# One row tile for both kinds of score, row parts on two row groups, and a running maximum in the first stripe of two layers

## The edit

`s_row` and `r1` become one row tile S1 = (1 - slope) * s, in `rows[:, S % 2, 0]`; R2 is slope * s minus the maximum. `score` is now max(S1, -(1 - slope) * t) + R2, and `relu` reads the same S1. The row parts (three bf16 parts of each value) lie at partitions 0 and 32, one half of the 1024 rows each, so the matmuls that read them take 3 or 9 partitions of one row group in place of 128. Of the tiles of a stripe 40 are scored by ScalarE in place of 37 (in the last stripe of all none in place of 3).

In the first stripe of layers 1 and 2 (`two_part`), tiles 0 to 55 use a maximum over the first 56 tiles, and tiles 56 to 63 the maximum over all. The accumulator is taken out at tile 56 ("early turn"), and multiplied by the exponential of the difference of both maxima before the rest is added. The last stripe of the layer before is finished inside this stripe, and the tiles run on from one layer into the next. `x_aug` is filled block by block. VectorE issues the score of a slot ahead of the maxima, and the maxima are spread in another way (`AHEAD` = 9).

```diff
     def by_relu(k):
         L, s, u = k // KT, k % KT // TS, k % TS
-        if L == 0:
+        if L == 0 or L == LAYERS - 1 and s == NS - 1:
             return False
-        if L == 2 and s == NS - 1:
-            return u < 3
-        return u < 3 or (u % 3 != 0 and u < 55)
+        return u % 8 not in (2, 5, 7)
...
+    def two_part(S):
+        return S >= NS and S % NS == 0
...
     def row_maxima_at(L, s, u):
         S = NS * L + s
         if s == NS - 1:
-            return [(S + 1, u - LATE)] if L < LAYERS - 1 and 0 <= u - LATE < TS - SB else []
+            if L == LAYERS - 1:
+                return []
+            if u >= TS - AHEAD:
+                return [(S + 2, u - TS + AHEAD)]
+            return [(S + 1, n) for n in range(SPLIT) if 6 + n * 7 // 8 == u]
         if L == 0:
             n = TS * s + u + AHEAD0
             return [(n // TS, n % TS)] if n < KT else []
-        return [(S + 1, n) for n in range(TS * u // MAX_TILES, min(TS, TS * (u + 1) // MAX_TILES))]
+        if u >= TS - AHEAD:
+            return [(S + 2, u - TS + AHEAD)] if s < NS - 2 else []
+        if s > 0:
+            return [(S + 1, u + AHEAD)]
+        first = [(S + 1, n) for n in range(AHEAD, 53)] + [(S, n) for n in range(SPLIT, TS)]
+        jobs = first + [(S + 1, n) for n in range(53, TS)]
+        return [job for i, job in enumerate(jobs) if i * (TS - AHEAD) // len(jobs) == u]
...
-                act.activation(z(k), s_row[:, :], ACT.Relu, bias=tb_col[:, lp, jb:jb + 1]).then_inc(relu_score, 1)
+                act.activation(z(k), rows[:, S % 2, 0, :], ACT.Relu, bias=tb_col[:, lp, jb:jb + 1]).then_inc(relu_score, 1)
...
-                dve.scalar_tensor_tensor(out=z(k), in0=r2, scalar=tb_col[:, lp, jb:jb + 1], in1=r1,
-                                         op0=ALU.subtract, op1=ALU.max).then_inc(max_score, 1)
+                dve.scalar_tensor_tensor(out=z(k), in0=rows[:, S % 2, 0, :], scalar=nb_col[:, lp, jb:jb + 1],
+                                         in1=rows[:, v % 2, 1, :], op0=ALU.max, op1=ALU.add).then_inc(max_score, 1)
...
+            def rescale_sums(S):
+                dve.wait_ge(fill_copied, fill_no[("early turn", S, 1)] + 1)
+                dve.wait_ge(rescale_done, S // NS)
+                then(dve.tensor_tensor(acc_sb[:, :, :], acc_sb[:, :, :], wide(e_small[:, 7, :], FA), ALU.mult))
+
+            def add_turned(S, h):
+                part = acc_sb[:, SB // 2 * h:SB // 2 * h + SB // 2, :]
+                dve.wait_ge(fill_done, fill_no[("turn", S, h)] + 1)
+                dve.tensor_tensor(part, misc[:, 0:SB // 2 * FA].rearrange("p (b f) -> p b f", b=SB // 2), part, ALU.add)\
+                   .then_inc(fill_copied, 1)
...
             for L in range(LAYERS):
-                if L > 0:
-                    S = NS * L
-                    for i in range(12):
-                        finish_rows(S - 1, i)
...
-                    for n in range(TS - SB, TS):
-                        row_maximum(S, n)
-                    rows_maximum(S)
...
                 if by_relu(k):
                     pe.wait_ge(relu_score, relus_to[k])
                     for h in range(2):
-                        pe.matmul(into[:, BANK * h:BANK * h + BANK], sel[:, 0, :], rows_sb[:, BANK * h:BANK * h + BANK],
+                        group = slice(low[h], low[h] + PARTS)
+                        pe.matmul(into[:, BANK * h:BANK * h + BANK], sel[group, 0, :], rows_sb[group, version_of(k) % 2, :],
                                   start=False, stop=False, skip_group_check=True)
...
             def add(k):
                 L, S, jb = k // KT, k // TS, k % TS
-                if jb == 0:
-                    pe.wait_ge(acc_copied, S)
-                    if L > 0:
-                        pe.wait_ge(aug_done, L)
+                fresh = jb == 0 or two_part(S) and jb == SPLIT
+                if fresh:
+                    pe.wait_ge(acc_copied, version_of(k))
+                if two_part(S) and jb % SB == 0:
+                    pe.wait_ge(aug_done, NS * (L - 1) + jb // SB + 1)
```

More of the change, by code:

```diff
@@ L29 @@
 AHEAD0 = 71
-MAX_TILES = 54
-LATE = 8
+AHEAD = 9
+SPLIT = 56
 LEAD = 2
@@ L80, in build, with version, version_of @@
         maxes_to.append((maxes_to[-1] if k else 0) + (not by_relu(k)))
[L83 to L91, removed]
+    def two_part(S):
+        return S >= NS and S % NS == 0
+    def version(S, early=False):
+        L = S // NS
+        return S if L == 0 else S + L - (1 if two_part(S) and early else 0)
+    def version_of(k):
+        return version(k // TS, k % TS < SPLIT)
+    TURN_AT = (1, 3)
+    EARLY_TURN_AT = (58, 63)
+    PARTS_AT = 57
+    S1_AT0, R2_AT0 = (58, 59), (60, 61)
+    S1_AT, R2_AT = (59, 60), (61, 62)
+    LATE_PARTS_AT, LATE_R2_AT = 48, (49, 51)
+    HSUM_FROM = 38
+    EMPTY_AT, EMPTY_AT_FIRST = (44, 45), (59, 60)
+    COLUMNS_AT = 31
+    LAST_TROW_AT = {33: 0, 35: 1, 36: 2}
+    ELU_AT, SQUARE_AT = 9, 17
     def trow_at(u):
-        at = {3: 0, 5: 1, 6: 2}
-        return (u // SB, at[u % SB]) if u % SB in at and u // SB < NS - 1 else None
+        c = u // (SB - 1)
+        at = {0: 0, 2: 1, 4 if c == 0 else 3: 2}
+        return (c, at[u % (SB - 1)]) if c < NS - 1 and u % (SB - 1) in at else None
     fill_no = {("hsum", 0): 0}
@@ L100, in count_fill @@
         fill_no[name] = len(fill_no)
[L102 to L106, removed]
     count_fill(("parts", 0))
-    count_rows(0)
+    for name in ("s1", "r2"):
+        for h in range(2):
+            count_fill((name, 0, h))
     for L in range(LAYERS):
-        if L > 0:
[L112 to L119, removed]
         for s in range(NS):
@@ L122, in build @@
             for u in range(TS):
-                if s > 0 and u in TURN_AT[L]:
-                    count_fill(("turn", S - 1, TURN_AT[L].index(u)))
-                if L > 0 and s == 0:
+                if S > 0 and u in TURN_AT:
+                    count_fill(("turn", S - 1, TURN_AT.index(u)))
+                if s == NS - 1 and L < LAYERS - 1 and trow_at(u):
+                    count_fill(("trow", L + 1) + trow_at(u))
+                if two_part(S):
+                    if u in LAST_TROW_AT:
+                        count_fill(("trow", L, NS - 1, LAST_TROW_AT[u]))
@@ L142, in build @@
-                if s == NS - 1 and L < LAYERS - 1 and trow_at(u):
-                    count_fill(("trow", L + 1) + trow_at(u))
+                    if u == LATE_PARTS_AT:
+                        count_fill(("parts", version(S)))
+                    if u in LATE_R2_AT:
+                        count_fill(("r2", version(S), LATE_R2_AT.index(u)))
+                if S < NS * LAYERS - 1:
+                    s1_at, r2_at = (S1_AT0, R2_AT0) if S < NS - 1 else (S1_AT, R2_AT)
+                    if u == PARTS_AT:
+                        count_fill(("parts", version(S + 1, True)))
+                    if u in s1_at:
+                        count_fill(("s1", S + 1, s1_at.index(u)))
+                    if u in r2_at:
+                        count_fill(("r2", version(S + 1, True), r2_at.index(u)))
@@ L144, in build @@
+                if two_part(S) and u in EARLY_TURN_AT:
+                    count_fill(("early turn", S, EARLY_TURN_AT.index(u)))
     for h in range(2):
         count_fill(("turn", NS * LAYERS - 1, h))
-    def max_no(S, n):
-        return TS * S + n + 1
     def row_maxima_at(L, s, u):
@@ L157, in row_maxima_at @@
             return [(n // TS, n % TS)] if n < KT else []
-        return [(S + 1, n) for n in range(TS * u // MAX_TILES, min(TS, TS * (u + 1) // MAX_TILES))]
+        if u >= TS - AHEAD:
[5 more added lines that the diff above has]
+        return [job for i, job in enumerate(jobs) if i * (TS - AHEAD) // len(jobs) == u]
+    max_no = {}
+    for n in range(AHEAD0):
+        max_no[(n // TS, n % TS)] = len(max_no) + 1
+    for k in range(LAYERS * KT):
+        for job in row_maxima_at(k // KT, k % KT // TS, k % TS):
+            max_no[job] = len(max_no) + 1
     ctx = ExitStack()
@@ L422, in power, with x_to_sums @@
                 pool.tensor_tensor(e_small[:, 5, :], e_small[:, 4, :], half[:, :], ALU.pow).then_inc(pow_done, 1)
-            for L in range(LAYERS):
-                if L > 0:
-                    S = NS * L
[L427 to L433, removed]
+            def x_to_sums(L, c):
+                blocks = slice(SB * c, SB * c + SB)
+                pool.wait_ge(pv_done, KT * L - TS + SB * (c + 1))
+                pool.wait_ge(x_done, NS * (L - 1) + c + 1)
+                pool.memset(x_aug[:, blocks, F - 1:F], 1.0)
+                pool.tensor_copy(x_aug[:, blocks, 0:F - 1], x_cur[:, blocks, 0:F - 1]).then_inc(aug_done, 1)
+            for L in range(LAYERS):
                 for s in range(NS):
                     S = NS * L + s
-                    if s > 0:
-                        power(S - 1)
+                    last = s == NS - 1 and L < LAYERS - 1
+                    if last:
+                        for c in range(2):
```

(160 more changed lines are left out.)

295 lines of the change are left out of this document (142 added, 153 removed).

## What the kernel has to compute

```python
e = leaky_relu(s[:, None] + t[None, :], slope)     # slopes 0.2, 0.2, 0.01
e = where(adj > 0, e, NEG_BIG)
h_prime = softmax(e, axis=1) @ h
x = layernorm(x + elu(h_prime))

# fourth layer
out = relu((adj.T @ x) @ U.T / adj.sum(axis=0)[:, None])
x = layernorm(x + out)
```

## The kernel as it stood

| What | before |
|---|---|
| median of 3 runs | 3922.5 us (3918.82 to 3922.57) |
| profiled execution, its time / its span | 3920.41 / 3918.6 us |
| PE busy | 3505.5 us (89%) |
| DVE busy | 3467.9 us (88%) |
| ACT busy | 3104.7 us (79%) |
| mean granted clock of TensorE | 0.964 |
| chain that ended last | PE 46%, DVE 29%, issue 17%, ACT 5%, DMA 2% |

### One profiled run, no edit

The page is one execution under the profiler, slowest core; times in us unless marked ns, Lnnn a source line. Parts: engine busy times, 40 slices in busy tenths (PEclk is TensorE's granted clock), DMA queues, the critical chain, the costliest instruction groups (busy, mean ns, idle before and its releaser), DMA issues.

```text
span 3918.6 us, 57290 instructions
## 1 busy us (share of the span) xinstructions
PE 3505.5 (89%) x21890; PEld 1579.5 (40%) x21890; DVE 3467.9 (88%) x5137; ACT 3104.7 (79%) x3152; POOL 185.6 (5%) x133
## 2 busy tenths in 40 slices
PE   4398989989899996999999999969999999999998
PEld 4133333333333332434433443424444444444776
DVE  6799999999999896898889887878988898888887
ACT  5688888888888655888888888948988898886765
POOL 0000000000000000000000000000000000000323
PEclk9699999999999997999999999979999999999998
DMA  9887777877777210111111111101111111212663
GB/s 307 315 278 252 248 255 256 265 241 255 257 259 252 92 54 33 65 65 65 66 65 67 65 66 64 65 33 65 70 71 65 65 65 69 71 67 87 237 229 114
DMA packets 124116, 546.95 MB, mean 140 GB/s; under 512 B 21440, under 2 KB 25536, under 8 KB 91072
## 3 DMA queue, kind: packets, MB, share of 16 engines
q1 hardware_dynamic: 121776, 541.18, 40.7%
q10 hardware_dynamic: 2064, 2.10, 0.3%
HBM read 474.02 MB, written 69.21 MB: 139 GB/s over the span
## 4 chain that ended last, share of the span: by engine, by line
PE 46%; DVE 29%; issue 17%; ACT 5%; DMA 2%; SPq 1%; POOL 0%; ACTq 0%; DVEq 0%; POOLq 0%
PE banks L1102 22%; DVE scrap L707 13%; PE banks L1086 10%; DVE banks L775 10%; PE banks L1198 6%; PE banks L1076 4%; DMA ring<-in_adj 2%; ACT prob L539 1%; ACT banks L531 1%; ACT ring L465 1%; PE banks L1029 1%; PE banks L1066 1%; DVE part_max L707 1%; PE banks L1143 0%; DVE acc_sb L810 0%
## 5 line engine op out<-in xcount | busy, mean ns | idle before, releaser
L1102 PE MATMUL banks<-prob,h_mem 128*64 128x512 f32 (+1 forms) x6144 | 2087.6, 614 | 25.1 <-ACT acc_t L514 15.3
L707 DVE CUSTOM_DVE_ANT_0 scrap<-ring,t_row 128x1024 int8<-128x1024 int8 x1536 | 1826.5, 1219 | 62.9 <-ACT ring L465 26.2
L775 DVE SCALAR_TENSOR_TENSOR banks<-rows,tb_col 128x1024 f32<-128x1024 f32 x978 | 1252.9, 1288 | 271.0 <-ACT prob L539 257.3
L539 ACT ACTIVATE prob<-banks,t_col 128x1024 f32<-128x1024 f32 x978 | 1085.4, 1110 | 344.7 <-PE banks L1086 341.8
L1086 PEld LDWEIGHTS banks<-big_diag,ring 128*128 128x128 fp8e4 x12288 | 753.1, 98 | 981.0 <-DVE banks L775 647.6
L1086 PE MATMUL banks<-big_diag,ring 128*128 128x128 bf16 x12288 | 954.1, 221 | 144.0 <-DVE banks L775 141.6
L539 ACT ACTIVATE prob<-banks,at_col 128x1024 f32<-128x1024 f32 x558 | 618.9, 1112 | 137.3 <-PE banks L1086 136.8
L1102 PEld LDWEIGHTS banks<-prob,h_mem 128*64 128x64 f32 (+1 forms) x6144 | 446.9, 136 | 441.7 <-issue 304.0
L531 ACT ACTIVATE banks<-ring,tb_col 128x1024 f32<-128x1024 f32 x558 | 621.8, 1115 | 0.2
L465 ACT ACTIVATE ring<-ring 128x1024 int8<-128x1024 int32 x512 | 537.0, 1049 | 65.1 <-DMA ring<-in_adj 65.0
L1076 PE MATMUL banks<-ring,sel 128*128 128x512 bf16 x1116 | 341.1, 388 | 0.0
(11 more groups left out here) (169 smaller groups left out, 890.7 us busy)
## 6 DMA issues: line engine op xcount, KB each, us to landing
ring<-in_adj SPq DMA_DIRECT2D x512, 512.0 KB, 4.5
ring<-mask_bytes SPq DMA_DIRECT2D x192, 1024.0 KB, 4.8
mask_bytes<-ring SPq DMA_DIRECT2D x64, 1024.0 KB, 7.6
out_x<-x_cur SPq DMA_DIRECT2D x8, 256.0 KB, 3.7
prob<-in_L_gnn_a SPq DMA_DIRECT2D x6, 0.2 KB, 8.0
prob<-in_L_gnn_W SPq DMA_DIRECT2D x3, 16.0 KB, 7.9
x_cur<-in_x ACTq DMA_DIRECT2D x1, 0.2 KB, 13.5
prob<-in_L_gnn_U SPq DMA_DIRECT2D x1, 16.0 KB, 7.2
```

The lines of the kernel that those rows point to most:

```text
L539: act.activation(prob[:, k % PROBS, :], z(k), ACT.Exp, bias=shift[:, lp, jb:jb + 1]).then_inc(exp_done, 1)
L707: dve.tensor_tensor_reduce(scrap[:, no % 2, :], chunk(g)[:, b, :], t_row[:, W * c:W * c + W], 1.0, -3.0e38, ALU.add, ALU.max, part_max[:, ...
L775: dve.scalar_tensor_tensor(out=z(k), in0=r2, scalar=tb_col[:, lp, jb:jb + 1], in1=r1, op0=ALU.subtract, op1=ALU.max).then_inc(max_score, 1)
L1102: last = pe.matmul(into, held_in, prob[:, k % PROBS, BANK * h:BANK * h + BANK], start=(jb == 0), stop=False, skip_group_check=True)
```

## Expected

All three engines were taken as close to full, TensorE tightest before the change and VectorE binding after it. From 3922 us, 55 for the holes and 85 for the row groups came off: 3782 us, range 3735 to 3885.

## Timing with the edit

Change in run time: -4.5%.

| What | before | after |
|---|---|---|
| median (runs) | 3920.66 us (4) | 3742.85 us (4; 3742.22 to 3747.58) |
| ratio | | 0.9552 (95% interval 0.9535 to 0.9568) |
| span of the profiled execution | 3918.6 us | 3740.2 us |
| PE / DVE / ACT busy | 3505.5 / 3467.9 / 3104.7 us | 3425.2 / 3418.5 / 3125.3 us |
| mean granted clock | 0.964 | 0.98 |

Faster by 178 us, where 140 were forecast. Where it came from is read from the starts of the 1,536 exponentials (`expo`, one a tile) in both traces. Stripes are numbered through the layers: 0 to 7, 8 to 15, 16 to 23.

What follows compares the result with a forecast made beforehand.

Steps and rivals of the forecast that it cites:

- VectorE's shorter list (42 scores fewer): VectorE, 356 of 400 us busy and binding after the change, gets 42 fewer scores of 1.3 us.
- The row groups: ScalarE-scored tiles: row-part pair side by side, 0.45 to 0.24 us; TensorE 251 to 144 us, 85 of 107 kept.
- VectorE as the tightest engine afterwards: Steady work of layers 1 and 2: TensorE no longer tightest; VectorE, with 356 of 400 us, binds.
- one score more in eight: Tile scoring: one score more in eight moves to ScalarE, which stays under VectorE.
- The joins of the layers: Two holes between layers close: 38 us each, 76 in all; VectorE's moved work gives back about half, net 55 us.
- Layer 0 and the last stage: Should not change, apart from the last stripe of layer 0, which takes nine maxima more.
- The slower rival: ScalarE-scored tiles: 600 x 0.65 = 390 us against 251, less 55 of the holes: 4006 us; slower 0.08.

## Looking back

### Why the time lay in the predicted range, and where the sum was wrong

The change made the kernel faster by 178 us (3920.7 to 3742.9); 140 were forecast, 3782 us, and the time lies in the range of 3735 to 3885 us. The direction was right, and both mechanisms named (the closed holes between layers, and the two row-part matmuls of a tile side by side) are there. The sum was not right: both of its terms were too large, and the largest cause was not in it. What was too much in the two terms stood in for a part of what was missing, so it is partly luck that the sum came within 39 us.

**The main cause is VectorE's new schedule.** Which tiles it scores (3 of every 8, evenly, in place of every third and then nine in a row), one maximum a tile, and the score ahead of the maximum. With these three put back as before and the rest of the change kept, the kernel took 3844 us: 101 us of the gain gone. TensorE's idle time there was 44 us in 600, after the change 11. The old choice of tiles put back alone took 3824 us, 81 us. Part of these 81 is a misfit that the kernel before didn't have, since the new spread puts a maximum beside every score: in the run of scores at the stripe's end a tile took 2.35 us, a maximum of 1.14 and a score of 1.2. The same number of tiles spread evenly took 3761 us. The prediction read VectorE's shorter list (42 scores fewer) only as room, and gave the order of its work no term at all.

A fourth part of the schedule moved too, and no run puts it back: the slots in which VectorE finishes the rows of the stripe before. In the kernel before, a steady stripe (one in the middle of a layer) took 3.7 us more in layer 1 than in layer 2, 130.0 against 126.3. In layer 1 VectorE also makes the columns of the next layer; two of these steps and two maxima stood ahead of a score, and TensorE waited 2.02 us for that score. After the change the two layers differ by 0.5 us (119.5 and 119.0). What the new slots gave of this, and what the order of score and maxima gave, stays open.

**The row groups: right in kind, too large in size.** The prediction took the pair of row-part matmuls from 0.45 to 0.24 us by running side by side, 107 us of TensorE's time in all, and expected 85 us of it to be kept. The pair does run side by side (both matmuls within 0.39 us), but to the mask's start it takes 0.32 us. With both matmuls put back on all 128 partitions the pair took 0.44 us and the kernel 3791.6 us: the row groups are worth 49 us. That is 600 x 0.12 = 72 us of TensorE's time, of which about two thirds were kept. The prediction also had VectorE as the tightest engine afterwards, with ScalarE below it. In 400 us of layer 1 TensorE stayed the fullest with 394 us busy, ScalarE had 378 and VectorE 375. And the "one score more in eight" that it moves to ScalarE is 3 in 64 (40 tiles of a stripe in place of 37); its count of 600 tiles was right.

**The joins of the layers.** The prediction counted 38 us for each of two holes and took back 21 in all for VectorE's work that moves into full stripes, net 55. The holes closed: TensorE was busy 9 of 40 us around the first, and is now 34 of 40. The stripes on both sides of the joins together fell by 61 us (339.9 to 320.4, and 313.6 to 272.1). Three of these four stripes, those of layers 1 and 2, also have the steady gain of their layers, 10.5, 10.5 and 7.3 us, so the joins by themselves gave about 33. What was underrated is the price inside: the first stripe of layer 1 takes 144.3 us and that of layer 2 140.4, where a steady one takes 119.5. It holds 63 maxima in 55 slots and the finishing of the layer before; there VectorE is busy 129.5 of 144.4 us, and TensorE 131.0. No run undid the running maximum alone, so these 33 us are an account from two traces and not a measured undoing. With the joined layers kept, the pair on 64 partitions and VectorE's old schedule back, the kernel took 3873 us. That is 39 us less than the kernel before, and the four stripes at the joins took 50.5 us less. So the joins gave between 33 and 50 us, for 55 forecast.

**Layer 0 and the last stage "should not change".** Nearly: stripes 0 to 6 fell by 7.8 us. In the kernel before, the granted clock fell to half for 3.4 us once in each of stripes 1 to 6; after, not once in these stripes. With the old schedule of VectorE stripes 0 to 6 took 1146.1 us, as before (1146.5), and the clock fell in three of them. In layer 0 that edit changes only whether the score or the maximum comes first, so that order gave the gain.

**The slower rival** was that the pair doesn't run side by side and that a change between small and full row groups costs 0.2 us a tile, 4006 us. The first half was wrong, the second has a grain of truth: with both matmuls on the same 64 partitions the pair took 0.54 us to the mask's start, over 128 it took 0.44, so a pair on part of the rows costs about 0.1 us more before the next full matmul. The Trainium skill, TensorEngine Tiling (Array Packing), section Key Properties, says that a change of the tiling mode drains TensorE. These 0.1 us agree with it.

Each cost here is a difference to one timing of the kernel after, and the kernel before moved by 5 to 9 us between the occasions, so each is good to some 9 us. Nor do they add up by simple undoing. Slowing the pair (on 64 partitions) cost 90 us alone, the old schedule 101 alone, both together 130. The engines are so close to each other (394, 375 and 378 us of 400 busy) that a loss on one hides part of a loss on another. So it is likely that neither part would have brought its whole value without the other, but how much each would give added alone to the kernel before was not tried. The shared row tile was not tried by itself either.

### What to carry to other kernels

Where three engines take turns on a few buffers and all are nearly full, as here, look at how the work of each is spread over the tiles, not only at its sum: the same number of tiles (37 for ScalarE) cost 63 us more with VectorE's in a run than evenly placed. Count for every tile what each engine has to do within it, and keep that sum under the tile time everywhere. A shorter instruction on the fullest engine brought about two thirds of its time here, and closing a hole brought less than the hole, as its work goes into stripes that are full already.

### What the runs showed of the hardware

- Two matmuls of 3 rows on partitions 0 and 32, each 385 ns, lay within 0.39 us; on all 128 partitions, or on the same 64, the pair took 0.60. The Trainium skill, TensorE: Matmul & The Clock Gate, section Why this matters for your kernels, says that slices which begin at different multiples of 32 partitions run at the same time; this trace agrees.
- The weight load of a full matmul after a pair on part of the rows started later than after a full pair: from pair to mask 0.54 us over 64 rows, 0.44 over 128.
- The granted clock fell behind a wait of TensorE in one stripe and not behind the same wait in another. In layer 1 of the kernel before, TensorE waited 2.02 us for a score at tile 30 of stripes 12 and 13 (counted from 0 through the layers). In stripe 12 the clock fell to half for 3.4 us right behind it, and tiles 28 to 31 took 10.7 us; in stripe 13 it did not, and they took 9.1. The same tiles of a stripe in layer 2, where the wait is absent, took 7.0 us. The timeline of the kernel before, TensorE, in stripe 12 and then in stripe 13:

```profile
2099.23 1.08 PE L1102 MATMUL banks<-prob,h_mem 128*64 128x512 f32 x4
2102.33 0.74 PE L1086 MATMUL banks<-big_diag,ring 128*128 128x128 bf16 x8 [2.02 <-DVE banks L775]
2102.99 1.98 PE L1102 MATMUL banks<-prob,h_mem 128*64 128x512 f32 x4
```

```profile
2230.76 1.08 PE L1102 MATMUL banks<-prob,h_mem 128*64 128x512 f32 x4
2233.86 0.62 PE L1086 MATMUL banks<-big_diag,ring 128*128 128x128 bf16 x8 [2.02 <-DVE banks L775]
2234.41 1.08 PE L1102 MATMUL banks<-prob,h_mem 128*64 128x512 f32 x4
```

One product (4 matmuls) takes 1.98 us in the first and 1.08 at the full clock: 1.2 against 2.4 GHz. So of the 3.7 us by which stripe 12's tiles exceed layer 2's, the wait cost 2.1 and the fall of the clock 1.6. The clock fell seven times in stripes 9 to 14, at least once in each, and after the change in no steady stripe.
